# Layer normalisation's 1/std moved behind the matmuls in two layers, and all products of a row tile accumulated in one PSUM region

**Profile.** How to read it: one execution, slowest core, us unless ns; L and a number is a source line. 1 busy time by engine, 2 the same in 40 slices (tenths; PEclk the granted TensorE clock), 3 DMA queues, 4 the chain that set the end, 5 groups by cost and what they waited for, 6 DMA issues and landing times.

```text
span 2471.1 us, 41888 instructions
## 1 busy us (share of the span) xinstructions
PE 2328.7 (94%) x13606; PEld 2005.9 (81%) x13606; DVE 1683.4 (68%) x3217; ACT 883.2 (36%) x1194; POOL 625.0 (25%) x834
## 2 busy tenths in 40 slices
PE   7999997888789999999999999999999899999998
PEld 5999995777677777777777888877888788888887
DVE  6766666666677666666666655557777777777777
ACT  5444445455554000000001344444444444444332
POOL 4112112666663000000000243432222122222332
PEclk9999998888889999999999999999999999999999
DMA  3444442333331000000010344444555455545663
GB/s 125 148 139 138 138 139 85 113 120 124 121 114 54 9 18 18 9 18 18 9 64 0 125 146 158 157 145 151 166 169 175 137 166 167 173 157 180 198 206 126
DMA packets 55421, 285.37 MB, mean 115 GB/s; under 512 B 6416, under 2 KB 13104, under 8 KB 55216
## 3 DMA queue, kind: packets, MB, share of 16 engines
q1 hardware_dynamic: 48800, 278.48, 34.3%
q10 hardware_dynamic: 6544, 6.03, 0.7%
HBM read 281.08 MB, written 3.41 MB: 115 GB/s over the span
## 4 chain that ended last, share of the span: by engine, by line
PE 45%; issue 35%; POOL 13%; DVE 3%; ACT 2%; DMA 0%; ACTq 0%; POOLq 0%; DVEq 0%; SPq 0%
PE bank L1240 17%; PE bank L1247 14%; PE bank L1208 5%; POOL VE L452 4%; PE bank L1234 3%; PE bank L1236 3%; POOL RSTD L456 3%; POOL CROSS L449 2%; POOL NM L458 2%; PE bank L1273 1%; POOL HN L464 1%; PE bank L1258 1%; POOL NMR L460 1%; ACT RAW L484 1%; ACT ROW L512 1%
## 5 line engine op out<-in xcount | busy, mean ns | idle before, releaser
L1240 PE MATMUL bank<-H,HI 128*128 128x512 f32 x3380 | 867.0, 406 | 22.6 <-DVE H L909 11.8
L1240 PEld LDWEIGHTS bank<-H,HI 128*128 128x128 f32 x3380 | 635.3, 194 | 165.4 <-issue 19.2
L452 POOL TENSOR_TENSOR VE<-MV,EPSC 128x1 f32<-128x1 f32 x156 | 235.5, 1509 | 1652.8 <-DVE MV L847 1652.8
L1247 PE MATMUL bank<-H,LO 128*128 128x256 f32 (+1 forms) x4056 | 563.9, 291 | 1.3 <-DVE LO L808 1.1
L1247 PEld LDWEIGHTS bank<-H,LO 128*128 128x128 f32 x4056 | 531.9, 195 | 18.2 <-DVE LO L808 3.0
L1208 PE MATMUL bank<-EHI,H 128*128 128x512 f32 x1664 | 525.8, 395 | 16.7 <-DVE ACC L1076 16.0
L1076 DVE SCALAR_TENSOR_TENSOR ACC<-bank,NODE,ACC 128x256 f32<-128x256 f32 x806 | 353.2, 480 | 198.8 <-PE bank L1208 185.7
L1208 PEld LDWEIGHTS bank<-EHI,H 128*128 128x128 f32 x1664 | 312.6, 188 | 96.1 <-DVE ACC L1076 21.0
L495 ACT ACTIVATE HI<-RAW 128x1664 fp32r<-128x1664 f32 x156 | 248.5, 1593 | 251.4 <-PE bank L1240 187.6
L1208 PE MATMUL bank<-ELO,H 128*128 128x512 f32 x832 | 327.6, 394 | 0.0
L808 DVE TENSOR_TENSOR LO<-RAW,HI 128x1664 fp32r<-128x1664 f32 x156 | 301.7, 1934 | 24.1 <-ACT HI L495 22.6
(11 more groups left out here) (143 smaller groups left out, 2570.7 us busy)
## 6 DMA issues: line engine op xcount, KB each, us to landing
RAW<-in_adjb SPq DMA_DIRECT2D x156, 832.0 KB, 4.5
RAWX<-in_adjb SPq DMA_DIRECT2D x52, 832.0 KB, 4.5
RAWY<-in_adjb SPq DMA_DIRECT2D x52, 832.0 KB, 4.5
RAWZ<-in_adjb SPq DMA_DIRECT2D x52, 832.0 KB, 4.4
EW<-in_e_w SPq DMA_DIRECT2D x16, 512.0 KB, 3.5
out<-X ACTq DMA_DIRECT2D x26, 128.0 KB, 1.8
X<-in_x SPq DMA_DIRECT2D x1, 2560.0 KB, 12.6
X<-in_x SPq DMA_DIRECT2D x1, 768.0 KB, 6.9
```

The lines of the kernel that those rows point to most:

```text
L452: nc.gpsimd.tensor_tensor(VE[:, 0:1], MV[:, 1:2], EPSC[:, :], ALU.add).then_inc(ve_done, 1)
L1240: mm = nc.tensor.matmul(pacc[s][:, :], lhs, both, start=begin, stop=end and j == HB - 1)
L1247: mm = nc.tensor.matmul(pacc[s][:, 0:w], LO[:, q, j * P:(j + 1) * P], H[:, q * HB + j, 0:w], start=False, stop=False, skip_group_check=True)
```

**Timings so far.**

| what | before |
|---|---|
| time, median of three | 2470.8 us |
| span of the profiled execution | 2471.1 us |
| TensorE (PE) busy over the span | 94% |
| VectorE (DVE) busy | 68% |
| ScalarE (ACT) busy | 36% |
| GpSimd (POOL) busy | 25% |
| layer 1: CROSS plus bias on GpSimd (L449) starts for the first and the last tile at | 423.06 and 775.99 us |
| 433 to 775 us: PE busy, granted TensorE clock | 282.72 of 342.00 us, 0.88 |
| 1420 to 1700 us (layer 2): PE busy, clock; wait for ROW | 268.14 of 280.00 us, 0.99; 4.7 us |
| mean duration of a 512-wide product (L1240), of a 258-wide and a 256-wide one of layer 0 (L1234, L1236) | 406, 284, 281 ns |
| in layer 1, one of each: X (L832), bn_stats (L842), bn_aggr (L847), ROW (L512) | 0.43, 0.42, 0.18, 0.60 us |

**Task.**

```python
def _layernorm(x, axis=-1, eps=1e-5):
    m = jnp.mean(x, axis=axis, keepdims=True)
    v = jnp.var(x, axis=axis, keepdims=True)
    return (x - m) / jnp.sqrt(v + eps)

# layer 0
h = relu(_layernorm(x))
deg = adj.sum(axis=1, keepdims=True) + 1.0
x = x + concatenate([h, adj @ (h @ neigh_W.T) / deg], -1) @ lin_W.T
# layer 1: tanh of the squared adjacency, at most 700 entries of a row kept
h = relu(_layernorm(x))
h2 = tanh(h @ W_proj + b_proj)
x = x + relu(new_adj @ (h2 @ W_gcn) + b_gcn)
# layer 2, with 32 weight matrices
h = relu(_layernorm(x))
node = h @ W1
hw = einsum('nc,kcf->nkf', h, W2)
x = x + relu(adj @ einsum('nk,nkf->nf', node, hw) + node @ b)
# layer 3
h = relu(_layernorm(x))      # first step: h1 = h @ W1 + b1
x = x + three graph convolutions, each with its own layer normalisation
```

**Modification.** In layers 0 and 1 both HI products and the LO product accumulate in the same 256 columns of PSUM, so that CROSS and SUM are gone there; in layer 1 the 512-wide product becomes two of 256. Layer 1's bias enters by one more product a tile (PICK with BROW, which holds the bias's high and low part in two rows). For the rows that go from layers 1 and 2 into the following products, ROW is relu(x - mean), without 1/std; the factor is applied to what comes out: 1/variance in NODE and the standard deviation at its later use, 1/std where layer 2's dense result is kept. The negative mean is computed on DVE in place of GpSimd. In layer 1 the transposes stand after the tile's first half, ScalarE copies HN out of PSUM in place of a sum on GpSimd, and the order on ScalarE and DVE changes.

```diff
-        def main_of(p, s):
+        def main_of(s):
             return pacc[s][:, 0:F]
 
-        def cross_of(p, s):
-            return pcross[s][:, 0:F] if p == LAYER0 else pacc[s][:, F:2 * F]
+        def cross_of(s):
+            return pacc[s][:, F:2 * F]
...
+            nc.gpsimd.memset(PICK[:, :].bitcast(F32), 0.0).then_inc(pick_set, 1)
+            pool.wait_ge(pick_set, 1)
+            nc.gpsimd.memset(PICK[0:1, :].bitcast(F32), 1.0).then_inc(pick_set, 1)
+            pool.wait_ge(pick_set, 2)
+            nc.gpsimd.memset(PICK[32:33, :].bitcast(F32), 1.0).then_inc(pick_set, 1)
...
+
+                    pool.wait_ge(mv_done, n + 1)
+                    nc.gpsimd.tensor_tensor(column(VE, k.t), MV[:, 1:2], EPSC[:, :], ALU.add).then_inc(ve_done, 1)
+                    pool.wait_ge(ve_done, n + 1)
                     if p == LAYER1:
 
-                        pool.wait_ge(par_in, par_count(p))
-                        pool.wait_ge(cross_ready, n + 1)
-                        nc.gpsimd.tensor_tensor(CROSS[:, :], CROSS[:, :], BIAS[:, :], ALU.add).then_inc(crossb_ready, 1)
-
-                    pool.wait_ge(mv_done, n + 1)
-                    nc.gpsimd.tensor_tensor(VE[:, 0:1], MV[:, 1:2], EPSC[:, :], ALU.add).then_inc(ve_done, 1)
-                    pool.wait_ge(ve_done, n + 1)
-                    if beyond(n):
-                        pool.wait_ge(row_ready, n)
-                    nc.gpsimd.tensor_tensor(RSTD[:, 0:1], VE[:, 0:1], HALF[:, 0:1], ALU.pow).then_inc(rstd_done, 1)
-                    pool.wait_ge(rstd_done, n + 1)
-                    nc.gpsimd.tensor_tensor(NM[:, :], MV[:, 0:1], MINUS[:, :], ALU.mult).then_inc(nm_done, 1)
-                    pool.wait_ge(nm_done, n + 1)
-                    nc.gpsimd.tensor_tensor(NMR[:, 0:1], NM[:, :], RSTD[:, 0:1], ALU.mult).then_inc(nmr_done, 1)
-                    if p == LAYER1:
-
-                        pool.wait_ge(htlo_ready, n + 1)
-                        nc.gpsimd.tensor_tensor(HN[:, k.t, :], HTHI[:, :].bitcast(F32), HTLO[:, :].bitcast(F32),
-                                                ALU.add).then_inc(ht_kept, 1)
+                        nc.gpsimd.tensor_tensor(column(RSTD, k.t), column(VE, k.t), MINUS[:, :], ALU.pow).then_inc(
+                            rstd_done, 1)
+                        nc.gpsimd.tensor_tensor(column(NMR, k.t), column(VE, k.t), PLUS[:, :], ALU.pow).then_inc(
+                            sd_done, 1)
+                        return
+                    nc.gpsimd.tensor_tensor(column(RSTD, k.t), column(VE, k.t), HALF[:, 0:1], ALU.pow).then_inc(
+                        rstd_done, 1)
+                    if p == LAYER0:
+                        pool.wait_ge(rstd_done, n + 1)
+                        pool.wait_ge(nm_done, n + 1)
+                        nc.gpsimd.tensor_tensor(column(NMR, k.t), column(NM, k.t), column(RSTD, k.t), ALU.mult).then_inc(
+                            nmr_done, 1)
...
+                if p <= LAYER1:
+                    return
                 n = T * p + k.t
                 act.wait_ge(lo_used, PRIME + 2 * (n + 1))
-                if beyond(n):
-                    act.wait_ge(sum_ready, n)
-                nc.scalar.activation(CROSS[:, :], cross_of(p, k.s), ACT.Copy).then_inc(cross_ready, 1)
+                act.wait_ge(sum_ready, n)
+                nc.scalar.activation(CROSS[:, :], cross_of(k.s), ACT.Copy).then_inc(cross_ready, 1)
...
                 if p < LAYER3A:
 
-                    act.wait_ge(nmr_done, n + 1)
+                    if p == LAYER0:
+                        act.wait_ge(nmr_done, n + 1)
+                    else:
+                        act.wait_ge(nm_done, n + 1)
                     if beyond(n):
                         act.wait_ge(rt_done, n)
-                    nc.scalar.activation(ROW[:, :], X[:, k.t, :], ACT.Relu, bias=NMR[:, 0:1],
-                                         scale=RSTD[:, 0:1]).then_inc(row_ready, 1)
+                    if p == LAYER0:
+                        nc.scalar.activation(ROW[:, :], X[:, k.t, :], ACT.Relu, bias=column(NMR, k.t),
+                                             scale=column(RSTD, k.t)).then_inc(row_ready, 1)
+                    else:
+                        nc.scalar.activation(ROW[:, :], X[:, k.t, :], ACT.Relu,
+                                             bias=column(NM, k.t)).then_inc(row_ready, 1)
...
-                if p == LAYER1 and beyond(k.t):
-                    act.wait_ge(ht_kept, k.t)
+                if p == LAYER1:
+
+                    nc.scalar.activation(HN[:, k.t, :], pt[:, 0:F], ACT.Copy).then_inc(ht_kept, 1)
...
-                    nc.scalar.activation(NODE[:, k.t, :], pd[:, 0:K], ACT.Copy).then_inc(dense_kept, 1)
+                    act.wait_ge(rstd_done, n + 1)
+                    nc.scalar.activation(NODE[:, k.t, :], pd[:, 0:K], ACT.Copy, scale=column(RSTD, k.t)).then_inc(
+                        dense_kept, 1)
...
+            nc.scalar.activation(BROW[:, :], BIAS[:, :], ACT.Copy).then_inc(brow_hi, 1)
...
                         nc.scalar.activation(NTT[:, :], pnode[:, 0:P], ACT.Copy).then_inc(ntt_ready, 1)
                     old = beyond(k.t)
                     new = k.before(T - 1)
+                    if p == LAYER1:
+                        squashed(p, k.next(), 0)
+                        if old:
+                            row(p, k.prev())
+                        hi(p, k.next(), 0)
+                        if old:
+                            turned(p, k.prev())
+                        squashed(p, k.next(), 1)
+                        hi(p, k.next(), 1)
+                        if old:
+                            dense_1(p, k.prev())
+                        return
                     if old:
                         cross(p, k.prev())
                     if new:
-                        squashed(p, k.next(), 0)
                         hi(p, k.next(), 0)
                     if beyond(k.t - 1):
                         dense_2(p, k.prev().prev())
                     if old:
                         row(p, k.prev())
-                    if new:
-                        squashed(p, k.next(), 1)
-                    if old:
                         turned(p, k.prev())
                     if new:
                         hi(p, k.next(), 1)
...
-                if p == LAYER1:
-                    dve.wait_ge(crossb_ready, t + 1)
-                dve.wait_ge(cross_ready, n + 1)
-                nc.vector.tensor_tensor(SUM[:, :], main_of(p, k.s), CROSS[:, :], ALU.add).then_inc(sum_ready, 1)
-                dve.wait_ge(sum_ready, n + 1)
-                if p == LAYER0:
-                    dve.wait_ge(rdeg_kept, t + 1)
-                    nc.vector.scalar_tensor_tensor(out=X[:, t, :], in0=SUM[:, :], scalar=RDEG[:, 0:1],
-                                                   in1=X[:, t, :], op0=ALU.mult, op1=ALU.add).then_inc(y_ready, 1)
-                elif p in (LAYER1, LAYER2):
-                    nc.vector.scalar_tensor_tensor(out=X[:, t, :], in0=SUM[:, :], scalar=0.0, in1=X[:, t, :],
-                                                   op0=ALU.max, op1=ALU.add).then_inc(y_ready, 1)
+                if p <= LAYER1:
+
+                    dve.wait_ge(lo_used, PRIME + 2 * (n + 1))
+                    if p == LAYER0:
+                        dve.wait_ge(rdeg_kept, t + 1)
+                        nc.vector.scalar_tensor_tensor(out=X[:, t, :], in0=main_of(k.s), scalar=RDEG[:, 0:1],
+                                                       in1=X[:, t, :], op0=ALU.mult, op1=ALU.add).then_inc(sum_ready, 1)
+                    else:
+                        nc.vector.scalar_tensor_tensor(out=X[:, t, :], in0=main_of(k.s), scalar=0.0, in1=X[:, t, :],
+                                                       op0=ALU.max, op1=ALU.add).then_inc(sum_ready, 1)
+                    dve.wait_ge(sum_ready, n + 1)
...
+                    dve.wait_ge(cross_ready, past(p, AFTER) + t + 1)
+                    nc.vector.tensor_tensor(SUM[:, :], main_of(k.s), CROSS[:, :], ALU.add).then_inc(sum_ready, 1)
+                    dve.wait_ge(sum_ready, n + 1)
+                    if p == LAYER2:
+                        nc.vector.scalar_tensor_tensor(out=X[:, t, :], in0=SUM[:, :], scalar=0.0, in1=X[:, t, :],
+                                                       op0=ALU.max, op1=ALU.add).then_inc(y_ready, 1)
...
-                    dve.wait_ge(nmr_done, n)
+                    dve.wait_ge(ve_done, n)
                 dve.wait_ge(st_done, n + 1)
                 nc.vector.memset(IDLE[:, 1:2], 0.0)
                 nc.vector.bn_aggr(MV[:, :], ST[:, :]).then_inc(mv_done, 1)
+                if p not in L3:
+
+                    dve.wait_ge(mv_done, n + 1)
+                    nc.vector.tensor_scalar(column(NM, t), MV[:, 0:1], -1.0, None, ALU.mult).then_inc(nm_done, 1)
...
-                if p in (LAYER2, LAYER3A, LAYER3B):
-
+                if p == LAYER2:
```

(114 more changed lines are left out.)

**After the run.** Faster: a run takes 4.3% less time than it did.

The changed kernel takes 2364.1 us (median of four, 2362.95 to 2364.46) against 2470.5 us for the kernel before: a ratio of 0.9566, 95% interval 0.9553 to 0.9580, or 106.4 us less.

The account below looks back on a forecast made before the run. Layer 1 was held to be bound by a four-engine loop making TensorE wait for ROW. Cutting 14.1 us a tile to 11.1 saves 78 us, less 6, plus 3 for layer 2: -75 us, to 2396 us, between 2378 and 2422.

Parts of the forecast that it names:

- The loop and what would be cut from it: Layer 1: TensorE waits for ROW; the way from last low products to transposes shrinks from 10.6 us to about 2.5 us.
- The sum: Whole kernel: 26 x 3.0 = 78 us from layer 1's tile, less 6, plus 3 for layer 2: -75 us.
- TensorE's work per tile: Layer 1: once nothing waits, TensorE's blocks set the tile, 11.0 us, or 11.1 us with the bias product.
- Layer 2: 3 us taken: Layer 2: the same wait for ROW is 4.7 us there, of which 3 us are counted as gain.
- The transitions: 6 us taken off: Layer 1: 6 us off the 78 us gain for the two transitions and for tiles where DVE is late.
- The wait costs twice: Layer 1: after a wait of about 3.5 us, 13 low products take 3.12 us in place of 1.71; clock 0.88.
- Splitting the wide product: Layer 1: cutting each 512-wide product in two costs little, 3.42 us against 3.16 a block, mostly tails.
- a rival of 107 us: Layer 1: each pair costs 284 + 281 ns, not 406; 676 pairs add 107 us, 2503 us; chance of slower 0.03.
- The earlier transposes: Layer 1: transposes come after half a tile, some 5 us in, past the 2.5 us way to ROW, so nothing should wait.

**Why the prediction was off: the direction held, the size did not.**

**The main cause.** Layer 1's tile of 14.12 us was set by a loop over four engines that ran through GpSimd several times: TensorE's transposes waited for the normalised row, this for 1/std, 1/std for statistics, these for a sum that GpSimd completed. The change cut that loop below TensorE's own work, and TensorE, now never idle, takes 10.25 us a tile. With only the normalisation part changed (no 1/std in the row, its negative mean on VectorE, HN copied by ScalarE) the kernel took 2380.7 us against 2473.4, which is 92.8 of the 106.4 us. With only the accumulation part (all products of a tile in one PSUM region, no CROSS and SUM) it took 2433.5 us, 39.9 us less. Both cut the same loop, and the gain ends where TensorE becomes the limit, at 10.25 us a tile: they do not add up.

**The loop and what would be cut from it.** The prediction said that TensorE waited for the row (62.0 us in 21 tiles), that the way from a tile's last low products to its row would shrink from 10.6 us to about 2.5 us, and that nothing would then wait. This held: X to the end of the row takes 2.74 us now, and the wait is gone. But the loop of the kernel before was drawn wrong at its start. It did not begin with the end of the low products: with 20 idle products ahead of the transposes they took 1.79 us in place of 3.12, and the tile stayed the same. In all 18 tiles from 480 to 735 us the sum of the halves started 0.71 to 0.73 us after DVE had ended LO (the low part of half a tile's adjacency), which stands on DVE behind HTLO and the squares; this is read from the trace, and no run moved LO alone. The loop also held HN. With HN alone taken off GpSimd the kernel took 2456.8 us against 2471.4. The sum went from the measured tile to the floor, so this error did not enter it.

**TensorE's work per tile: the term that was mis-sized.** I took 11.1 us, adding up block durations (2 x 3.16 + 2 x 1.71 + 0.44 + 0.84) and the bias product. It is 10.25 us. Each block's duration includes the end of its last product, under which the next block already runs: a 256-wide product lasts 0.28 us and the next starts after 0.118. Over 26 tiles that is 0.85 x 26 = 22 us of the 32 us by which the forecast missed. The prediction named these tails and did not take them out. The rows of the kernel before had the pace: 13 products of 256 columns took 1.71 us and one alone 0.28, so that they start (1.71 - 0.28) / 12 = 0.12 us apart. The Trainium skill (TensorE: Matmul & The Clock Gate, Back-to-back issue gap) says that the spacing of products is what matters for sustained throughput, and for 256 columns it gives an isolated gap of 262 cycles, by estimate 0.109 us at 2.4 GHz. The trace shows 0.118 us, a little more.

**Layer 2: 3 us taken, 10.2 us measured.** The listed wait for the row was 4.7 us in 20 tiles, 0.24 a tile. The tile lost 0.44 us (11.02 to 10.58), with the normalisation part alone too (10.58), and nothing with the accumulation part alone (11.03). The rest is again the tail of a block. One tile before and one after:

```profile
1501.84 3.16 PE L1240 MATMUL bank<-H,HI 128*128 128x512 f32 x13
1505.20 0.44 PE L1273 MATMUL bank<-IDN,ROW 128*128 128x128 f32 x2 [0.20 <-ACT ROW L512]
```
```profile
1407.82 3.17 PE L1284 MATMUL bank<-H,HI 128*128 128x512 f32 x13
1410.82 0.38 PE L1329 MATMUL bank<-IDN,ROW 128*128 128x128 f32 x2
```

The list counts the wait from the end of the last wide product. Without a wait the transposes start under that product: 3.00 us after the block's start, against 3.36 us. Over the steady tiles the mean is 3.00 against 3.40 us, and what follows the transposes starts 0.22 us after them against 0.27. That makes 0.45 us, the whole difference.

**The transitions: 6 us taken off, some 4 us gained.** Going into layer 1, its first tile came 3.8 us earlier. Its first two distances went from 18.81 and 14.17 us to 8.90 and 9.15, together 15 us, 7.2 more than two steady tiles give (7.7). At the layer's end the last two distances went from 12.60 and 9.66 us to 10.25 and 10.94, which is only 1.1 us, 6.6 less than two steady tiles give. So layer 1's last tile comes 101.2 us earlier, where the prediction had 78 - 6 = 72 us.

**"The wait costs twice".** The prediction took the half-speed products behind a long wait (13 low products in 3.12 us in place of 1.71) for a second cost. It was not one. With 20 idle products ahead of the transposes the granted clock from 480 to 735 us rose from 0.89 to 1.00 (2.4 GHz throughout), and the tile stayed at 14.13 us, 2475.0 us in all against 2473.4. The sum did not use this step, as it went from the measured tile to the floor.

**Splitting the wide product.** The prediction held it to be nearly free, against a rival of 107 us. This held: the same cut made in the changed kernel's layer 2, where TensorE sets the tile, cost 0.12 us a tile, 2368.2 us in all. The rival summed durations of overlapping products.

**The earlier transposes.** The prediction let "nothing should wait" rest on their place after half a tile. They did not matter: put back behind the third block, the kernel took 2363.9 us.

**What to carry to other kernels.**

When a stage is bound by a loop over engines, its time after the change is the floor of the next limit; take that from the distance of starts in a stretch where that engine is already full, never from the sum of block durations. Two cuts in one loop are worth the better one plus what is left down to the floor, so try each alone before keeping both. Here a low clock beside a wait was a symptom: fill the wait with idle work before you count the clock as a cost. A one-column operation on GpSimd is worth a look at what DVE runs beside it.

**What the runs showed of the hardware.**

**Small GpSimd operations lasted about until the long DVE operation beside them ended.** Timeline of the kernel before:

```profile
644.34 1.89 DVE L800 SCALAR_TENSOR_TENSOR RAWX<-RAWX 128x1664 f32<-128x1664 f32 x1
...
644.48 1.80 POOL L452 TENSOR_TENSOR VE<-MV,EPSC 128x1 f32<-128x1 f32 x1 [1.99 <-DVE MV L847]
646.15 1.88 DVE L808 TENSOR_TENSOR LO<-RAWX,HI 128x1664 fp32r<-128x1664 f32 x1
...
646.36 2.08 POOL L456 TENSOR_TENSOR RSTD<-VE,HALF 128x1 f32<-128x1 f32 x1
...
648.52 0.19 POOL L458 TENSOR_TENSOR NM<-MV,MINUS 128x1 f32<-128x1 f32 x1
```

VE, an addition of one column, took 1.80 us here, from 644.48 to 646.28, while DVE's squares ran until 646.23. The same addition took 0.19 us in the timeline after, where it began ahead of DVE's LO. RSTD took 2.08 us beside LO, and ended 0.4 us after it. It took 0.55 us where it began ahead of LO, with DVE idle (in the kernel with HN moved: RSTD at 605.18, LO at 605.41). So most of the 3.9 us for VE and RSTD, which I had taken for GpSimd's own slowness, was waiting for DVE; 0.19 + 0.55 = 0.74 us would be left. It went the other way too: in the kernel before, LO took 2.43 us at 639.46, where GpSimd's HN was still running as it began, and 1.88 us at 646.15. The Trainium skill (SBUF — State Buffer, Who interferes with whom) states that a DVE tensor_tensor with both inputs in SBUF contends with GpSimd's reads; these rows agree for tensor_tensor and for the two-input scalar_tensor_tensor.

**The granted clock follows the waits within a tile.** From 650 to 653 us, right behind a wait of 3.54 us, the kernel before was granted 0.50 (1.2 GHz), and 1.00 from 654 to 658 us. With the idle products in the wait it was 1.00 in both. Over 480 to 735 us that made 0.89 and 1.00, at equal time.
